# Softmax denominators on two engines: which key tiles VectorE sums, in how many pieces, and when GpSimd adds its part

**Trace summary.** How to read it: one execution, slowest core, us unless ns; L and a number is a source line. 1 busy time by engine, 2 the same in 40 slices (tenths; PEclk the granted TensorE clock), 3 DMA queues, 4 the chain that set the end, 5 groups by cost and what they waited for, 6 DMA issues and landing times.

```text
span 1595.6 us, 31576 instructions
## 1 busy us (share of the span) xinstructions
PE 1393.6 (87%) x11944; PEld 598.1 (37%) x11944; DVE 1238.8 (78%) x2943; ACT 739.9 (46%) x1026; POOL 1062.5 (67%) x526
## 2 busy tenths in 40 slices
PE   3577743599999999999999999999999999999956
PEld 2566632233333333333333333333333333333324
DVE  7898877788778778887887888788788887778525
ACT  5222233255545544554455455455554555444513
POOL 5466520067777777777777777777777777777860
PEclk9777866599999999999999999999999999999978
DMA  3000010000000000000000000000000000000000
GB/s 101 1 0 0 1 53 0 1 2 8 8 8 16 8 8 8 17 8 8 8 19 12 8 17 8 8 8 16 8 8 8 17 8 8 8 8 8 9 22 27
DMA packets 37525, 20.02 MB, mean 13 GB/s; under 512 B 27280, under 2 KB 32400, under 8 KB 37264
## 3 DMA queue, kind: packets, MB, share of 16 engines
q1 hardware_dynamic: 37392, 18.21, 4.4%
HBM read 16.89 MB, written 1.18 MB: 11 GB/s over the span
## 4 chain that ended last, share of the span: by engine, by line
PE 45%; POOL 21%; DVE 13%; ACT 4%; issue 4%; POOLq 0%; DVEq 0%; ACTq 0%
POOL accP L1288 19%; PE ps L681 16%; PE ps L570 5%; DVE junk L1098 5%; PE ps L657 4%; PE ps L663 4%; PE ps L660 4%; DVE arena L1146 3%; PE ps L640 3%; POOL accP L1277 3%; PE ps L586 2%; PE ps L608 2%; ACT big L870 2%; PE ps L595 2%; PE ps L669 1%
## 5 line engine op out<-in xcount | busy, mean ns | idle before, releaser
L1098 DVE CUSTOM_DVE_ANT_0 junk<-ps,dist 128x512 f16<-128x512 f32 x1024 | 664.2, 688 | 209.2 <-PE ps L570 205.1
L1288 POOL TENSOR_TENSOR accP<-accP,big 128x1024 f32<-128x1024 f32 x320 | 754.7, 2358 | 78.1 <-ACT big L870 41.3
L870 ACT ACTIVATE big<-ps 128x1024 f32<-128x1024 f32 x512 | 496.6, 1022 | 535.6 <-PE ps L663 387.2
L681 PE MATMUL ps<-big,arena 128*64 128x512 f32 x1024 | 485.1, 596 | 0.0
L683 PE MATMUL ps<-big,arena 128*64 128x512 f32 x1024 | 485.1, 596 | 0.0
L1284 POOL TENSOR_TENSOR accP<-big 128x1024 f32<-128x1024 f32 x32 | 75.3, 2353 | 295.5 <-ACT big L870 295.5
L1146 DVE TENSOR_REDUCE arena<-big 128x128 f32<-128x512 f32 x256 | 262.4, 1047 | 10.7 <-POOL accP L1277 10.7
L570 PE MATMUL ps<-arena 64*128 64x512 f16 x1024 | 201.5, 389 | 19.3 <-DVE mx L1098 17.8
L681 PEld LDWEIGHTS ps<-big,arena 128*64 128x64 f32 x1024 | 130.7, 137 | 215.5 <-issue 168.6
L657 PE MATMUL ps<-arena 64*128 64x512 f16 x1024 | 194.9, 377 | 0.0
L663 PE MATMUL ps<-arena 64*128 64x512 f16 x1024 | 194.8, 377 | 0.0
(11 more groups left out here) (171 smaller groups left out, 1720.8 us busy)
## 6 DMA issues: line engine op xcount, KB each, us to landing
rec_b<-rec_row SPq DMA_DIRECT2D x62, 128.0 KB, 2.9
BK<-in_bk SPq DMA_DIRECT2D x32, 52.0 KB
big<-in_w SPq DMA_DIRECT2D x1, 1536.0 KB, 6.0
diag<-in_diag SPq DMA_DIRECT2D x8, 128.0 KB
out<-x SPq DMA_DIRECT2D x4, 256.0 KB, 2.3
dist<-in_dist SPq DMA_DIRECT2D x1, 992.0 KB, 5.1
den_c<-den_sb SPq DMA_DIRECT2D x62, 2.0 KB, 2.0
rec_row<-rec_c SPq DMA_DIRECT2D x62, 2.0 KB, 1.8
```

The costliest lines, as they stand in the source:

```text
L681: nc.tensor.matmul(PV[0:64, :], V1[:, a, J, 0:64], PS[:, place(s), 0, :], start=J == 0, stop=J == NT - 1)
L870: nc.scalar.activation(PS[:, place(s), :, :], ps[:, b:b + 2, :], ACT.Exp).then_inc(exp_done, 1)
L1098: nc.vector.tensor_tensor_reduce(out=junk[:, g % MXB, :], in0=ps[:, 5 + g % MXB, :], in1=dist[:, c0:c0 + 512], scale=1.0, scalar=-3.0e38, ...
L1288: nc.gpsimd.tensor_tensor(accP[:, u % 2, :, :], accP[:, u % 2, :, :], PS[:, place(s), :, :], ALU.add).then_inc(sum_pool, 1)
```

**Timings so far.**

| what | value |
|---|---|
| time, median of 3 runs | 1598.74 us (1597.48 to 1599.05) |
| the profiled execution | 1597.44 us, span 1595.6 us |
| TensorE, busy share of the span | 87% |
| VectorE | 78% |
| GpSimd | 67% |
| ScalarE | 46% |
| chain that ended last | PE 45%, POOL 21%, DVE 13%, ACT 4% |

**Reference program.**

```python
def _L1_attn_ref(x, ln_gamma, ln_beta, Wq, Wk, Wv, Wo):
    B, S, _ = x.shape                      # x: (1, 2048, 128)
    xn = layer_norm(x, ln_gamma, ln_beta)
    q, k, v = heads(xn @ Wq), heads(xn @ Wk), heads(xn @ Wv)
    att = jnp.einsum('bhid,bhjd->bhij', q, k) / DIM_HEAD ** 0.5
    att = att + alibi_bias(S, N_HEADS)[None]
    p = jax.nn.softmax(att, axis=-1)
    out = jnp.einsum('bhij,bhjd->bhid', p, v)
    return out.transpose(0, 2, 1, 3).reshape(B, S, INNER) @ Wo
```

**Change tried.** VectorE sums key tiles 2 to 5 instead of 0 to 3, in 16 pieces of 64 columns instead of 8 of 128. The pieces lie in steps 3 to 7 (three, three, three, three, four) instead of steps 2 to 7 (one, one, one, one, two, two). GpSimd begins with tiles 0 and 1, goes on with 6 to 14, adds VectorE's part and then tile 15; it still makes 12 adds in a block. The ring of eight places now holds GpSimd's tiles 0, 1 and 6 to 15, and the normalisation of the block before follows the fifth add instead of the fourth.

```diff
--- before.py
+++ after.py
@@ -51,11 +51,13 @@
 M_UNIT = 64.0
 D_UNIT = 16.0
 POS_UNIT = 1024.0
-NDVE = 4
+DVE_TILES = (2, 3, 4, 5)
+POOL_TILES = tuple(J for J in range(NT) if J not in DVE_TILES)
+NDVE = len(DVE_TILES)
 NRING = 8
 NADD = NT - NDVE
-PIECES = 8
-PIECES_AT = {2: (0,), 3: (1,), 4: (2,), 5: (3,), 6: (4, 5), 7: (6, 7)}
+PIECES = 16
+PIECES_AT = {3: (0, 3), 4: (3, 6), 5: (6, 9), 6: (9, 12), 7: (12, 16)}
 AHEAD = 20
 
 NORM_OF = (0, 1, 3, 4)
@@ -146,23 +148,26 @@
 def place(s):
 
     u, J = divmod(s, NT)
-    return J if J < NDVE else NDVE + ((NT - NDVE) * u + J - NDVE) % NRING
+    if J in DVE_TILES:
+        return DVE_TILES.index(J)
+    return NDVE + (len(POOL_TILES) * u + POOL_TILES.index(J)) % NRING
 
 
 def before_in_ring(s):
 
     u, J = divmod(s, NT)
-    i = (NT - NDVE) * u + J - NDVE - NRING
+    i = len(POOL_TILES) * u + POOL_TILES.index(J) - NRING
     if i < 0:
         return None
-    uo, e = divmod(i, NT - NDVE)
-    return uo * NT + NDVE + e
+    uo, e = divmod(i, len(POOL_TILES))
+    return uo * NT + POOL_TILES[e]
 
 
 def adds_until(s):
 
     u, J = divmod(s, NT)
-    return NADD * u + max(J - NDVE - 1, 0) + 1
+    e = max(POOL_TILES.index(J) - 1, 0)
+    return NADD * u + e + (J == POOL_TILES[-1]) + 1
 
 
 def build(nc, io):
@@ -857,7 +862,7 @@
 
                 u, J = divmod(s, NT)
                 act.wait_ge(qk_done, s + 1)
-                if J < NDVE:
+                if J in DVE_TILES:
                     if u:
                         act.wait_ge(pv_done, s - NT + 1)
                         act.wait_ge(sum_dve, PIECES * u)
@@ -1138,11 +1143,11 @@
             def sum_piece(u, i):
 
                 if i == 0:
-                    dve.wait_ge(exp_done, NT * u + NDVE)
+                    dve.wait_ge(exp_done, NT * u + DVE_TILES[-1] + 1)
                     if u:
                         dve.wait_ge(sum_pool, NADD * u)
-                h, part = divmod(i, 4)
-                cs = slice(P * part, P * part + P)
+                h, part = divmod(i, PIECES // 2)
+                cs = slice(D1 * part, D1 * part + D1)
                 nc.vector.reduce_sum(accD[:, h, cs], PS[:, 0:NDVE, h, cs].rearrange("p s q -> p q s"),
                                      AX.X).then_inc(sum_dve, 1)
 
@@ -1173,7 +1178,7 @@
                     item(side_item(K))
                 if k == 5 and u + 1 < NU:
                     maxima_done(u + 1)
-                for i in PIECES_AT.get(k, ()):
+                for i in range(*PIECES_AT.get(k, (0, 0))):
                     sum_piece(u, i)
             u = NU - 1
             g = NUMBER[("den", u)]
@@ -1270,18 +1275,18 @@
 
             def add(u, e):
 
-                s = NT * u + NDVE + e + 1
-                if e == NADD - 1:
+                if e == NADD - 2:
                     pool.wait_ge(sum_dve, PIECES * (u + 1))
                     pool.wait_ge(sum_pool, NADD * u + e)
                     nc.gpsimd.tensor_tensor(accP[:, u % 2, :, :], accP[:, u % 2, :, :], accD[:, :, :],
                                             ALU.add).then_inc(sum_pool, 1)
                     return
+                s = NT * u + POOL_TILES[min(e + 1, len(POOL_TILES) - 1)]
                 pool.wait_ge(exp_done, s + 1)
                 if e == 0:
                     if u >= 2:
                         pool.wait_ge(mx_full, NUMBER[("den", u - 2)] + 1)
-                    nc.gpsimd.tensor_tensor(accP[:, u % 2, :, :], PS[:, place(s - 1), :, :], PS[:, place(s), :, :],
+                    nc.gpsimd.tensor_tensor(accP[:, u % 2, :, :], PS[:, place(NT * u), :, :], PS[:, place(s), :, :],
                                             ALU.add).then_inc(sum_pool, 1)
                 else:
                     pool.wait_ge(sum_pool, NADD * u + e)
@@ -1299,7 +1304,7 @@
             for u in range(NU):
                 for e in range(NADD):
                     add(u, e)
-                    if e == 3 and u:
+                    if e == 4 and u:
                         normalise(u - 1)
```

**Predicted.** The prediction took GpSimd to set the pace in the second attention, with TensorE lacking slack in first blocks. It summed 1598.7 + 10.5 (seven first blocks) - 2 (last blocks) = 1607 us, range 1596.5 to 1613 us.

**After the run.** Change in run time: +0.72%.

The changed kernel takes 1609.65 us (median of 4 runs, 1609.56 to 1610.62) against 1598.57 us for the kernel before in the same comparison: 11.1 us more, ratio 1.0072 (95% interval 1.0054 to 1.0089). The profiled execution took 1609.73 us with a span of 1607.9 us, 12.3 us more than the span before. In the changed kernel the lines lie four or five further down: 1151 is VectorE's piece, 1103 the maxima, 1281 GpSimd's add of VectorE's part, 1293 its tile adds, 613 the denominator.

What follows compares the result with a forecast made beforehand.

Steps and rivals of the forecast that it cites:

- GpSimd's loop keeps its length: Second attention, tile 6 to GpSimd's last add: eleven adds again after the change, so the 28.42 us loop stays as long.
- Three pieces cost about 0.6 us more per step than one: VectorE, steps 3, 4 and 5: three 64-column pieces take 1.65 us against 1.03 for one of 128, +0.6 us each.
- The first block of a pair has no slack, and about 1.5 us appear there: First block of a head pair, with next pair's projections: TensorE has no slack against GpSimd, so about 1.5 us appears.
- Only first blocks were counted: Second attention: the 1.5 us loss was put in seven first blocks of head pairs only, 10.5 us in all.
- Two us back in the last blocks: Last blocks: the normalisation, one tile later, should shed waits like 1.87 us; 2 us taken back.
- VectorE in time for GpSimd: GpSimd's loop from tile 6: nine tile adds, VectorE's part and tile 15 were counted, with no wait for VectorE's part.

**Why the prediction was right, and where it missed.**

The forecast was 1607 us, slower by 8.4 us; measured were 11.1 us more. Main cause: VectorE sums three pieces of 64 columns in each of steps 3 to 5 instead of one of 128, comes late to the maxima, and TensorE, which waits for the PSUM banks that VectorE empties, reaches the denominators later in the first and second of the four blocks of seven head pairs. With the new pieces alone in the old kernel the time was 1612.9 us, against 1599.1; with GpSimd's new order and tiles and the old pieces it was 1596.9 us; with the new order and all sixteen pieces, but in the steps of before, 1599.9 us.

**GpSimd's loop keeps its length.** Held. From tile 6 to its last add GpSimd needs 28.42 us before, and in the second block of the changed kernel again 28.39 us (841.71 to 870.10). The adds of tiles 0 and 1 moved into time in which GpSimd was waiting. The third and fourth blocks of a pair, which carry few projections, show it: they took 37.7 us before and after, and in the third TensorE waits for GpSimd at the denominator, for 1.48 us before and 1.14 us after (timelines of TensorE, before and after).

```profile
899.29 1.08 PE L608 MATMUL ps<-accP,ones 128*64 128x512 f32 x4 [1.48 <-POOL accP L1277]
```

```profile
908.56 1.08 PE L613 MATMUL ps<-accP,ones 128*64 128x512 f32 x4 [1.14 <-POOL accP L1293]
```

So there a late VectorE only uses up time in which TensorE waited.

**Three pieces cost about 0.6 us more per step than one.** Held in size. From the first piece of a step to the maxima were 0.96 us for one of 128 columns and are 1.53 us for three of 64, 0.57 us more. The estimate of 0.55 us for a piece of 64 columns met a mean of 0.595 us, of which about 0.51 us is spacing, since neighbours overlap. The Trainium skill, Vector Engine (DVE) Microarchitecture Reference, section 5.2 (Measured stream behaviour on trn2), states 1.73 ns a column, measured on a two-source XOR of which one source hops 4 KiB at every element, and about 75 ns for each instruction. An estimate by that page, carried over to this reduction with its one hopping source, is 961 ns for 512 elements, beside the 0.96 us of the trace, and 518 ns for 256, beside 0.51 us.

**The first block of a pair has no slack, and about 1.5 us appear there.** Held in size; it measured 1.35 us. That it came so close is partly luck. The forecast added 0.6 us for each of steps 3, 4 and 5 and took 0.4 us back for step 6. Beside the same order with the old pieces, TensorE falls behind by 0.54, 0.34 and 0.38 us after the pieces of these three steps, less than VectorE's 0.57 us, and step 6 returns nothing: 0.11 us more are lost on the way to the denominator. Before, TensorE reached the denominator 0.16 us after GpSimd's end and without idle time; after, 1.04 us after it. With the sixteen pieces put back into the old steps in these blocks alone their length falls from 39.81 to 38.73 us. Busy shares do not show this: VectorE is busy 78% of the span both times.

**Only first blocks were counted.** This step failed. The prediction multiplied by seven first blocks and gave the second blocks nothing. Those carry query projections in steps 2 and 3, and there too the maxima come 1.53 us after the first of three pieces. VectorE, TensorE and GpSimd in such a block of the changed kernel (timelines):

```profile
844.27 1.60 DVE L1151 TENSOR_REDUCE arena<-big 128x64 f32<-128x256 f32 x3
845.80 0.68 DVE L1103 CUSTOM_DVE_ANT_0 junk<-ps,dist 128x512 f16<-128x512 f32 x1
```

```profile
846.63 0.39 PE L575 MATMUL ps<-arena 64*128 64x512 f16 x2 [0.55 <-DVE mx L1103]
...
870.83 1.08 PE L613 MATMUL ps<-accP,ones 128*64 128x512 f32 x4
```

```profile
867.75 2.35 POOL L1293 TENSOR_TENSOR accP<-accP,big 128x1024 f32<-128x1024 f32 x1
```

TensorE waits 0.55 us for a bank after the three pieces of step 3, where the trace of the kernel before lists no wait, and comes to the denominator 0.73 us after GpSimd's end at 870.10 us, where before it came 0.23 us after it. The block grew from 39.21 to 39.68 us: 0.47 us in each of seven pairs, 3.3 us, more than the 2.7 us that the forecast lacked. With the pieces of the first blocks alone put back into the old steps the second blocks stayed at 39.69 us, so the loss comes from their own pieces.

**Two us back in the last blocks.** Held, in sum. The last four blocks took 144.23 us before and 142.13 us after. With the old pieces and the new order they took 141.40 us, so the order gives 2.8 us and the pieces take 0.7. The traces point to the normalisation: before it waited 2.12 us and 1.87 us for its reciprocals in the second and third of these blocks, after it does not wait (timeline of GpSimd after, third of the four).

```profile
1491.40 9.89 POOL L1293 TENSOR_TENSOR accP<-accP,big 128x1024 f32<-128x1024 f32 x4 [4.51 <-ACT big L875]
1501.23 1.28 POOL L1302 TENSOR_TENSOR o_nrm<-o_raw,rec_b 128x512 f32<-128x512 f32 x1
```

That block lasts 33.74 us instead of 35.61, just those 1.87 us. The second gains only 0.61 us (36.11 to 35.50), the first loses 0.38 (39.08 to 39.46). The place of the normalisation was not tried apart from the rest of the order.

**VectorE in time for GpSimd.** The forecast did not see that VectorE's part, now needed one add earlier, would come late: GpSimd waits about 0.65 us for it in the first blocks. It cost nothing there. With the new pieces and VectorE's part added last, GpSimd did not wait and was done 1.54 us ahead of TensorE, and the block still took 39.81 us.

The sum as measured: 7 x 1.35 + 7 x 0.47 - 2.1 = 10.6 us in the traces' blocks, beside 11.1 us between the medians.

**What to carry to other kernels.**

Work on an engine that runs in order is priced by the step into which it is put and not by its total: VectorE's pieces take 12 us more in busy time (274.6 against 262.4), yet under the same order of GpSimd the same sixteen pieces cost about 13 us or 3 us (1609.7 or 1599.9 us, beside 1596.9 us with the eight old ones) by where they stand. Put filler work into steps that carry little other work of that engine, and look for slack at every meeting point of two engines, block by block: a block in which TensorE waited 1.48 us for GpSimd kept its length, one in which it came last, with no idle time ahead of the denominator, lost 1.35 us. An add that moves into time in which its engine was waiting leaves the loop as long as it was, if the chain behind the last wait has as many links as before.

**What the runs showed of the hardware.**

A reduction over four places 4 KiB apart costs 0.96 us for 512 elements and 0.51 us for 256, from start to start with the next instruction, so two small pieces take 0.06 us more than one large one. GpSimd's adds of 128x1024 fp32 took 2.36 us before and after (means 2358 and 2359 ns), whatever VectorE's pieces were.
